# Distance coordinates of a graph layer formed in bands and picked on VectorE, one distance product, reciprocals written wide, and a reordered end of each stage

### Which function is being tuned?

```python
h = jnp.maximum(_layernorm(x, axis=-1), 0.0)
x = x + _L0_gnn_ref(h, adj, adj, W_q, W_k, W_v, W_e, W_o)
    # scores = q k / sqrt(HD) + edge_bias, masked by adj; softmax; attn v; out @ W_o.T
h = jnp.maximum(_layernorm(x, axis=-1), 0.0)
x = x + _L1_gnn_ref(h, adj, ...)
    # h = relu(bn(conv1(xc))); h = bn(conv2 of 17 taps(h)); x_conv = relu(h + xc)
    # s = x @ w_se.T + b_se                         (3 coordinates of each node)
    # sq = jnp.sum(s * s, axis=-1)
    # dist = sq[:, :, None] + sq[:, None, :] - 2.0 * jnp.einsum('bnd,bmd->bnm', s, s)
    # A = jnp.exp(-dist) * mask;  msg = relu(x @ w_msg.T + b_msg);  x_nmp = A @ msg
    # r, z, n gates of (x_conv, x_nmp) and x;  return (1.0 - z) * nn_ + z * x
```

### What does the change do?

- The coordinates are formed by four products in full float32, one for each graph of the group, each into its own band of 32 rows, beside the fourth scores; the weight holds eight copies of the three coordinate rows in a band. The three-part product of the whole group is gone.
- ScalarE writes the coordinates and a second, scaled version (2 activations of 128x128) in place of the two of 3x512 into U. VectorE forms the squares and picks, with per-row factors made once at the start (`pick_rows`), the two sides U and V (9 instructions in a step), behind the fourth row maximum. The two transfers from U to V are gone.
- One fp32r product, U against the four blocks of V side by side, stands for the four distance products; it is behind `weigh(1)`. The exponential of the distances moves behind the second copy of probabilities.
- VectorE's reciprocals write 128x128 elements each, broadcast, and ScalarE's widening copy is gone.
- In the later part of a step the orders change: the hidden gate's product is behind the spread of the reciprocals, n_hi is copied behind aT, and VectorE and GpSimd do parts in another order.

```diff
@@ -142,8 +144,14 @@
         odd_res = sb("odd_res", [P, G, HALF])
-        U = sb("U", [P, G, P])
-        V = sb("V", [P, G, P])
+        band = sb("band", [P, BAND])
+        copy = sb("copy", [P, COPIES])
+        kind = sb("kind", [P, 6])
+        pick = sb("pick", [P, 7])
+        coord = sb("coord", [P, P])
+        coord_hi = sb("coord_hi", [P, P], F32R)
+        U = sb("U", [P, P], F32R)
+        V = sb("V", [P, G, P], F32R)
         msg = sb("msg", [P, G, P])
@@ -185,7 +193,9 @@
         ps_qk = bank[1], bank[0]
-        ps_adjT, ps_s3, ps_v = bank[4], bank[4], bank[5]
+        ps_adjT, ps_v = bank[4], bank[5]
+        ps_coord, ps_scaled, ps_u, ps_s3 = (bank[7][:, i * P:(i + 1) * P] for i in range(4))
+        ps_v_side = ps_scaled
         ps_r, ps_gin = bank[0], bank[1]
@@ -290,10 +301,11 @@
             block_src[W_PAIR + k - 1] = c2_n[:, :, 2 * k]
-        batches = [range(b, min(b + 4, BLOCKS)) for b in range(0, BLOCKS, 4)]
-        LD_VEC = 14
+        batches = [range(b, min(b + 4, end)) for start, end in ((0, W_PAIR), (W_PAIR, BLOCKS))
+                   for b in range(start, end, 4)]
+        LD_VEC = 15
         SU = 4 + len(batches)
-        FIRST_PAIRS = 4 + W_PAIR // 4
+        FIRST_PAIRS = 4 + (W_PAIR + 3) // 4
         ps_setup = bank[6], bank[7]
@@ -309,20 +321,21 @@
                 sp.dma_start(n, w).then_inc(ld_w1, 16)
+            sp.wait_ge(zeros_made, 1)
+            sp.dma_start(se_n[0:COPIES * COORDS, :],
+                         w_se.unsqueeze(0).to_broadcast([COPIES, COORDS, P])).then_inc(ld_w1, 16)
             sp.dma_start(xt[:, 1], x_g[1]).then_inc(x_in[1], 16)
-            sp.wait_ge(zeros_made, 1)
             sp.dma_start(ih_n, w_ih.rearrange("(g o) c -> o g c", o=P)).then_inc(ld_w2, 16)
             sp.dma_start(hh_n, w_hh.rearrange("(g o) c -> o g c", o=P)).then_inc(ld_w2, 16)
-            for row in (0, 32, 64):
-                sp.dma_start(se_n[row:row + 3, :], w_se).then_inc(ld_w2, 16)
             sp.dma_start(c2_n, conv2_w).then_inc(ld_c2, 16)
...
                 sp.dma_start(vec_n[row:row + 3, :], v.rearrange("(g o) -> g o", o=P)).then_inc(ld_vec, 16)
-            for row in (0, 32, 64):
-                sp.dma_start(se_bias[row:row + 3, :], b_se.unsqueeze(1)).then_inc(ld_vec, 16)
+            for row in range(0, P, BAND):
+                sp.dma_start(se_bias[row:row + COPIES * COORDS, :],
+                             b_se.unsqueeze(0).to_broadcast([COPIES, COORDS]).unsqueeze(2)).then_inc(ld_vec, 16)
             sp.dma_start(msg_bias[:, :], b_msg.unsqueeze(0).to_broadcast([P, P])).then_inc(ld_vec, 16)
@@ -347,11 +360,6 @@
                                      qk_split[n][:, :, :].bitcast(F32)).then_inc(qk_out[n], 16)
-                if has(t - 1):
-                    groups(sp, u_made, t - 1)
-                    sp.dma_start(V[0:3, :, :], U[0:3, :, :]).then_inc(v_rows, 16)
-                    sp.dma_start(V[64:67, :, :], U[32:35, :, :]).then_inc(v_rows, 16)
                 if has(t + 1):
@@ -460,10 +464,10 @@
                                              ).then_inc(iv_ready, 1)
-                elif has(t + 2):
-                    rstd(mv1, ve1, rstd1, moments1, var1_made, rstd1_made, t + 2)
                 if has(t):
                     rstd(mv2, ve2, rstd2, moments2, var2_made, rstd2_made, t)
+                if has(t + 2) and not (isinstance(t, int) and t == -1):
+                    rstd(mv1, ve1, rstd1, moments1, var1_made, rstd1_made, t + 2)
                 if has(l):
@@ -582,14 +586,6 @@
                 if has(l):
-                    groups(act, s_full, l)
-                    groups(act, dist_full, l - 1)
-                    count(act, v_rows, 32 * l)
-                    for row, f in ((0, ACT.Identity), (32, ACT.Square)):
-                        last = nc.scalar.activation(U[row:row + 3, :, :].rearrange("p b n -> p (b n)"),
-                                                    ps_s3[row:row + 3, :], f, bias=se_bias[row:row + 3, :])
-                    last.then_inc(u_made, 1)
-                if has(l):
                     groups(act, pair_made, l)
@@ -602,34 +598,34 @@
                     groups(act, odd_added, l - 1)
+                    groups(act, s_full, l)
                     nc.scalar.activation(odd[:, :, :], ps_odd, ACT.Copy).then_inc(odd_made, 1)
+                    groups(act, coord_split, l - 1)
+                    nc.scalar.activation(coord[:, :], ps_s3, ACT.Identity, bias=se_bias[:, :])
+                    groups(act, odd_made, l)
+                    nc.scalar.activation(ps_scaled, ps_s3, ACT.Identity, bias=pick[:, 6:7], scale=pick[:, 4:5]
+                                         ).then_inc(coord_made, 1)
                 copy_probT(0)
...
                 exp(t, 2)
+                copy_probT(1)
                 if has(l):
...
                     nc.scalar.activation(near[:, :], ps_dist, ACT.Exp, scale=2.0).then_inc(near_made, 1)
-                copy_probT(1)
                 exp(t, 3)
                 copy_probT(2)
-                if has(l):
-                    groups(act, nmp_full, l)
-                    groups(act, gin_full, l - 1)
-                    nc.scalar.activation(n_hi[:, :], ps_nmp, ACT.Copy).then_inc(n_hi_made, 1)
-                if has(t):
-                    groups(act, rden_made, t, G)
-                    groups(act, spread_full, t - 1)
-                    nc.scalar.activation(rden_wide[:, :, :],
-                                         rden[:, :, :].rearrange("p b h -> p (b h)").unsqueeze(2)
-                                         .broadcast_to([P, G * H, HD]), ACT.Copy).then_inc(rden_widened, 1)
                 copy_probT(3)
...
                     nc.scalar.activation(aT[:, :], ps_spread, ACT.Copy).then_inc(spread_made, 1)
+                if has(l):
+                    groups(act, nmp_full, l)
+                    groups(act, gin_full, l - 1)
+                    nc.scalar.activation(n_hi[:, :], ps_nmp, ACT.Copy).then_inc(n_hi_made, 1)
                 if has(l):
@@ -672,6 +668,33 @@
+            def pick_rows():
+                dve.wait_ge(ld_vec, 16 * LD_VEC)
+                dve.wait_ge(ident_made, 2)
+                dve.wait_ge(const_made, 1)
+                V_.tensor_reduce(band[:, :], ident[:, :].rearrange("p (b j) -> p j b", b=G), AX_X, ALU.add).then_inc(picks, 1)
+                dve.wait_ge(picks, 1)
+                V_.tensor_reduce(copy[:, :], band[:, 0:COPIES * COORDS].rearrange("p (g r) -> p g r", r=COORDS),
+                                 AX_X, ALU.add).then_inc(picks, 1)
+                dve.wait_ge(picks, 2)
+                sides = ((copy[:, 0:3], copy[:, 3:6], copy[:, 6:8]),
+                         (copy[:, 0:8:3], copy[:, 1:8:3], copy[:, 2:8:3]))
+                for side, kinds in enumerate(sides):
+                    for k, chosen in enumerate(kinds):
+                        last = V_.tensor_reduce(kind[:, 3 * side + k:3 * side + k + 1], chosen, AX_X, ALU.add)
+                last.then_inc(picks, 1)
+                dve.wait_ge(picks, 3)
+                for side in range(2):
+                    V_.tensor_tensor(pick[:, side:side + 1], kind[:, 3 * side:3 * side + 1],
+                                     kind[:, 3 * side + 1:3 * side + 2], ALU.subtract)
+                    V_.tensor_scalar(pick[:, 2 + side:3 + side], kind[:, 3 * side + 2:3 * side + 3], -0.5, None, ALU.mult)
+                V_.tensor_tensor(pick[:, 4:5], kind[:, 2:3], kind[:, 5:6], ALU.add).then_inc(picks, 1)
+                dve.wait_ge(picks, 4)
+                V_.tensor_scalar(pick[:, 5:6], pick[:, 4:5], -1.0, 1.0, ALU.mult, ALU.add).then_inc(picks, 1)
+                dve.wait_ge(picks, 5)
+                V_.scalar_tensor_tensor(pick[:, 6:7], se_bias[:, :], pick[:, 4:5], pick[:, 5:6], ALU.mult, ALU.add)
             def parameters():
@@ -745,6 +768,10 @@
                                          ).then_inc(odd_added, 1)
+                def even_columns():
+                    if has(l):
                         groups(dve, odd_added, l)
@@ -777,7 +804,9 @@
                         count(dve, exp_made, g * G + (b + 1))
-                        V_.reciprocal(rden[:, b], sums[:, b]).then_inc(rden_made, 1)
+                        groups(dve, spread_full, g - 1)
+                        V_.reciprocal(rden_wide[:, b * H:(b + 1) * H, :],
+                                      sums[:, b].unsqueeze(2).broadcast_to([P, H, HD])).then_inc(rden_made, 1)
@@ -827,7 +856,24 @@
                     row_max(t, 3)
+                    if has(l):
+                        groups(dve, coord_made, l)
+                        V_.tensor_tensor(ps_coord, coord[:, :], ps_scaled, ALU.mult)
+                        V_.tensor_tensor(coord_hi[:, :], coord[:, :], ps_scaled, ALU.mult).then_inc(coord_split, 1)
+                        groups(dve, coord_split, l)
+                        V_.tensor_scalar(ps_u, ps_coord, kind[:, 1:2], pick[:, 2:3], ALU.mult, ALU.add)
```

(88 more changed lines are left out.)

### What does the profiler show before the change?

The page is one execution under the profiler, slowest core; times in us unless marked ns, Lnnn a source line. Parts: engine busy times, 40 slices in busy tenths (PEclk is TensorE's granted clock), DMA queues, the critical chain, the costliest instruction groups (busy, mean ns, idle before and its releaser), DMA issues. The chain is left out here.

```text
span 629.2 us, 14939 instructions
## 1 busy us (share of the span) xinstructions
PE 573.1 (91%) x4922; PEld 511.0 (81%) x4922; DVE 455.2 (72%) x964; ACT 478.6 (76%) x1550; POOL 474.1 (75%) x342
## 2 busy tenths in 40 slices
PE   3666799999999999999999999999999999999893
PEld 2555688889898888888898988888888988879792
DVE  3583577787887878787878878777878878775532
ACT  2384696969797897969697878969696978869431
POOL 6948196978979696978889796969789796952233
PEclk9766799999999999999999999999999999999997
DMA  6928191826445281917354362918263443700000
GB/s 204 219 75 176 39 199 35 201 59 177 89 135 116 101 167 33 227 41 181 70 163 94 126 135 74 194 33 209 58 170 82 146 88 107 146 18 19 2 18 17
DMA packets 51532, 69.85 MB, mean 111 GB/s; under 512 B 4537, under 2 KB 38992, under 8 KB 47280
## 3 DMA queue, kind: packets, MB, share of 16 engines
q1 hardware_dynamic: 51504, 69.50, 45.8%
HBM read 48.32 MB, written 20.97 MB: 110 GB/s over the span
## 5 line engine op out<-in xcount | busy, mean ns | idle before, releaser
L533 ACT ACTIVATE prob<-prob,minus_max 128x128 f32<-128x128 f32 x512 | 198.2, 396 | 11.0 <-DVE minus_max L773 11.0
L412 POOL TENSOR_TENSOR prob<-prob,neg 128x1024 f32<-128x1024 f32 x64 | 157.9, 2467 | 5.0
L408 POOL TENSOR_TENSOR prob<-adj_t,we 128x1024 f32<-128x1024 f32 x64 | 124.0, 1938 | 15.0 <-PE ps_t L1076 10.3
L533 ACT ACTIVATION_READ_ACCUMULATOR prob<-prob,minus_max 128x1 f32 x512 | 100.0, 195 | 0.0
L773 DVE TENSOR_REDUCE minus_max<-prob 128x8 f32<-128x1024 f32 x64 | 77.8, 1215 | 1.2
L1076 PE MATMUL ps_t<-ident,prob 128*128 128x128 f32 x512 | 70.9, 283 | 0.6 <-ACT probT L544 0.6
L544 ACT ACTIVATE probT<-ps_t 128x512 f32<-128x512 f32 x128 | 69.0, 594 | 0.5 <-PE ps_t L1076 0.5
L731 DVE TENSOR_TENSOR prob<-ps_s,prob 128x1024 f32<-128x1024 f32 x48 | 57.8, 1204 | 13.4 <-PE ps_s L987 13.2
L471 POOL TENSOR_TENSOR late<-ghn,late 128x512 f32<-128x512 f32 x16 | 25.6, 1599 | 53.9 <-issue 51.3
L1076 PEld LDWEIGHTS ps_t<-ident,prob 128*128 128x128 f32 x512 | 59.1, 145 | 7.9 <-issue 3.6
L1088 PE MATMUL ps_s<-probT,v_pad 128*32 128x128 f32 x1024 | 40.5, 285 | 15.4 <-ACT probT L544 15.4
(11 more groups left out here) (201 smaller groups left out, 1737.5 us busy)
## 6 DMA issues: line engine op xcount, KB each, us to landing
Q<-qk_dram SPq DMA_DIRECT2D x64, 256.0 KB, 4.6
qk_dram<-q_split SPq DMA_DIRECT2D x16, 512.0 KB, 2.8
qk_dram<-k_split SPq DMA_DIRECT2D x16, 512.0 KB, 3.5
K<-qk_dram SPq DMA_DIRECT2D x32, 256.0 KB, 7.5
K<-qk_dram SPq DMA_DIRECT2D x64, 128.0 KB, 8.1
xt<-in_x_dram SPq DMA_DIRECT2D x16, 256.0 KB, 4.2
adj_t<-in_adj_dram SPq DMA_DIRECT2D x16, 256.0 KB, 2.8
xr<-in_x_dram SPq DMA_DIRECT2D x16, 256.0 KB, 2.8
```

The source lines that it names most:

```text
L408: gp.tensor_tensor(prob[:, b], adj_t[:, parity, b].unsqueeze(1).broadcast_to([P, H, P]), we[:, :].unsqueeze(2).broadcast_to([P, H, P]), AL ...
L412: gp.tensor_tensor(prob[:, b], prob[:, b], neg[:, b].unsqueeze(1).broadcast_to([P, H, P]), ALU.add).then_inc(edge_made, 1)
L533: last = nc.scalar.activation(prob[:, b, h], prob[:, b, h], ACT.Exp, bias=minus_max[:, b, h:h + 1], accum_out=sums[:, b, h:h + 1])
```

### How fast was the old version?

| | us |
|---|---|
| time, median of 3 runs (lowest, highest) | 630.09 (629.97, 632.24) |
| the profiled execution, its own time | 631.01 |
| its span in the trace | 629.2 |
| PE busy | 573.1 (91%) |
| PEld (weight loads, overlapping PE) busy | 511.0 (81%) |
| DVE busy | 455.2 (72%) |
| ACT busy | 478.6 (76%) |
| POOL busy | 474.1 (75%) |

### What was predicted before the run?

TensorE and ScalarE were taken as level, ScalarE pacing the softmax. Delayed transposes (0.8) plus the hidden-gate product (0.7) gave 1.5 us per stage, 22 us over fifteen, less some 3 at the ends: 649 us, range 618 to 662.

### Faster or slower?

Change in run time: +7.0%.

The changed kernel took 674.15 us (median of four; 672.83 to 676.35) against 630.43 us: the ratio is 1.070 (95% interval 1.068 to 1.073), slower by 44 us.

The account below looks back on a forecast made before the run.

Parts of the forecast that it names:

- the first mechanism: ScalarE's distance exponential waits for weigh and distance product; fourth exponentials 1.5 us later, TensorE's last transposes late: 1.5 us per stage.
- the one on VectorE: VectorE gets about 2 us of coordinate work and wider reciprocals, unpriced; it has gaps and stays just off the path.
- the sum: Per stage, 0.8 us later transposes plus 0.7 for the hidden-gate product: 1.5 us; fifteen stages 22 us, ends returning some 3.
- The ends of the kernel: Shorter ends, outside the fifteen stages, return some 3 us.
- TensorE's shorter work: TensorE's products ahead of its wait for the second probabilities' copy: 1.1 us less per stage, giving a longer wait, no gain.
- ScalarE's lost coordinate activations: ScalarE loses two coordinate activations (1.36 us), but first exponentials wait for the maximum: only 0.1 us comes of it.

### Why the kernel became slower, and where the forecast was short

The forecast was 649 us, 618 to 662; the kernel took 674. The direction was right, and so was the first mechanism, near enough in size. The step that failed is the one on VectorE: it was to take about 2 us of coordinate work and wider reciprocals and "stay just off the path". It did not: TensorE waited for it, and the granted clock fell behind that wait, which cost 17 us that were not in the sum. The ends of the kernel, put at 3 us shorter, were 4 us longer.

**The main cause, some 23 of the 44 us: the distance product is behind the second weighing, the exponential of the distances behind it, the fourth exponentials behind that, and the hidden gate's product behind the fourth transposes.** The forecast let ScalarE wait for the second weighing and the distance product, start the fourth exponentials about 1.5 us late, and TensorE's fourth transposes 0.8 us late; with the hidden gate's product (0.7 us) now behind them it gave 1.5 us a stage. In the changed kernel ScalarE idled 1.18 us for the distances, and the fourth exponentials started 1.42 us later in the stage. Two kernels that kept the late product and lost only the low clock (in one TensorE's third transposes moved ahead of the pair taps, in the other filler stood in its idle time) had stages of 36.42 and 36.40 us against 34.88 before, 1.5 us more, and took 657 and 658 us. In both the fourth transposes started 24.00 us behind the reset gate's activation, where they stood at 23.28 in the kernel before: 0.72 us later. The hidden gate's product then took 0.79 us. The forecast had put the transposes at 302.6 us of the trace of before, which is 24.08 us into its stage; its own terms (300.48, 0.55 and 1.5) add up to 302.53, or 24.01.

In the kernel before, the four distance products moved to the same late place, with the order that goes with them and nothing added on VectorE, cost 31 us (661.16 us): the late place is enough for such a loss. ScalarE waited longer there, 1.85 us for four products in place of 1.18 for one.

**It is not the only thing that makes it.** With the distance product ahead of the second weighing and narrow reciprocals, the fourth transposes started 0.17 us earlier than in the kernel before, and yet the kernel took 653.77 us, only 5 less than the changed kernel with narrow reciprocals alone (658.58), and the stage was 1.4 us longer than before. Two things stood in place of the late distances. VectorE, with 3 us of coordinate work in the stage, did its fourth reciprocal 1.74 us later than in the kernel before, and TensorE, waiting for it, came to the next product 0.76 us later; and the hidden gate's product, 0.78 us, was behind the transposes and not ahead of them. Putting the hidden gate's product back in the kernel with the third transposes ahead shortened the stage by 0.38 us (653.66 us). So several limits lie close to each other, and taking one away shows the next. No kernel with the early product, the hidden gate's product in its old place and VectorE's new work was run, so how the 23 us divide stays open.

**What the sum left out, 17 of the 44 us: the low clock behind TensorE's idle time.** The forecast had VectorE's coordinate work at about 2 us and no price for the reciprocals, and it had no term for the clock. VectorE forms U and V from the end of the fourth maximum until 316.85, 2.9 us, then writes a reciprocal that takes 0.95 us instead of 0.20, and only then the even sums. TensorE idled 0.97 us for them, about 1 us after an idle time of 0.89. The granted clock then fell from 1.00 to 0.50 (1.2 of 2.4 GHz) for some three microseconds. Nine products of pair taps took 2.08 us (318.68 to 320.76) instead of 1.20 (299.90 to 301.10 in the kernel before), and eight transposes 1.51 instead of 0.93. An estimate from these rows: without those 1.46 us (0.88 and 0.58) TensorE would have been at the fourth transposes 23.76 us into the stage, ahead of the 24.00 at which the late copy lets them start, so that the idle time by itself would have cost nothing. It got there at 25.22. Eight transposes of filler in the idle time, work that is thrown away, bear this out: with them the clock stayed at 1.00, the fourth transposes started at 24.00, and the time went from 674.15 to 658.04 us. The Trainium skill, "TensorE: Matmul & The Clock Gate" (Part 1), puts it that "the default state is throttled, and activity releases the throttle"; the trace agrees, with 0.50 granted after two microseconds that held 0.34 and 0.28 us of work, and 1.00 kept where filler took the second idle time.

**TensorE's shorter work, 1.1 us a stage by the forecast, gave nearly nothing, as forecast.** It lies ahead of the second weighing, which waits for ScalarE's copy: 0.80 us before, 0.89 after. That weighing came 0.38 us earlier in the stage, not 1.1.

**ScalarE's lost coordinate activations gave little, as forecast.** The forecast allowed 0.1 us, because the first exponentials wait for VectorE's maximum. They start 9.02 us into the stage after and 9.39 before, with 0.55 us of waiting for the maximum after.

**The wide reciprocals were not a cost by themselves.** They went from 198 to 947 ns, 3 us a stage, but alone in the kernel before they made no difference (631.14 us). In the changed kernel, narrow ones gave 658.58 us, because one of them stands between the coordinates and the even sums. The cost came from where they stood, and through the clock.

**The ends: forecast 3 us shorter, measured 4 us longer.** The first reset gate's activation came at 109.40 us instead of 104.08. One step with the late distance product lies ahead of it, which accounts for some 2.7 of these 5.3 us. What in the opening did the rest was not tried.

### What carries over to other kernels?

Before a small product is moved to a later place, follow its consumer: here an exponential stood ahead of other work in ScalarE's list, waited 1.2 us, and started the fourth exponentials 1.4 us late in every stage, while most of TensorE's saved time went into a wait it already had. Taking the late product away again gave 5 us, not 23, as VectorE's added work and another product's place held nearly the same time: a loss can have more than one sufficient cause. Two idle times of TensorE close to each other have to be priced with the clock behind them: an idle time that would have been hidden cost 1.1 us a stage through it, and another order of TensorE's list, or even discarded work, kept the clock up. An engine with enough idle time on average (VectorE 77% busy) can still be late at the one place where another waits for it.

### What did the runs show of the hardware that was not expected?

- A reciprocal on VectorE of 128x128 elements takes 947 ns, one of 128x8 took 198: 6.2 ns for each element more of a row ((947 - 198) / 120).
- VectorE instructions that read two tensors from SBUF take very different times: the product with the adjacency 0.88 us at 318.54 in the changed kernel and 2.38 where it was moved behind the even columns, beside a product of GpSimd of 2.08 us. The odd part of the convolution took 0.47 us at 319.95, when GpSimd was idle, and 1.75 in the run with the distance product ahead, beside GpSimd's 1.90 and 2.43 us products. The Trainium skill, "SBUF — State Buffer" (SBUF: two separate sides), calls the port pair that the two share "an exclusive lock, not a bandwidth split". These rows agree with that; no run here isolates it. For this kernel it means that moving VectorE's work into a gap on TensorE's side can put it beside GpSimd's work and more than double its length.
